# A decoder kernel on one core: the routed stage's norm and turning moved into the latent stage's loop, one router pass for all tiles, and its down matmuls put between gate and up matmuls

## Chip, core and metric

The kernel runs on one core of a Trainium2 chip. The metric is device time in microseconds (us), the median of several executions. One execution was also profiled; its rows are read below. TensorE (PE; its weight loads PEld), VectorE (DVE), ScalarE (ACT), GpSimd (POOL) and SyncE (SP, which issues plain DMAs) each work through a queue of their own in order, and wait for one another on semaphores.

## What is computed

A decoder of two layers on x (64 sequences of 64 tokens, 128 channels, float32), each layer with self-attention, cross-attention and a feed-forward part, and a layer norm ahead of each part. The part that matters here is the feed-forward of the first layer: a shared gated product for each token, and a routed one, in which each token goes to two of eight experts and each expert takes at most 640 tokens, in the order of the tokens.

```python
def _L0_ffn_ref(x, router_w, rg, ru, rd, sg, su, sd):
    ...
    capacity = max(int(CAP_FACTOR * T / E), 1)
    xf = x.reshape(T, h)
    xn = xf * jax.lax.rsqrt(jnp.mean(xf * xf, axis=-1, keepdims=True) + eps)
    logits = xn @ router_w.T
    probs = jax.nn.softmax(logits, axis=-1)
    topk_p, topk_i = jax.lax.top_k(probs, K)
    rw = topk_p / jnp.sum(topk_p, axis=-1, keepdims=True)
    ...
    order = jnp.argsort(~sel, axis=1, stable=True)
    dispatch = order[:, :capacity]
    ...
    xg = xf[dispatch]
    gate = jax.nn.silu(jnp.einsum('ech,ehi->eci', xg, rg))
    up = jnp.einsum('ech,ehi->eci', xg, ru)
    eout = jnp.einsum('eci,eih->ech', gate * up, rd)
    ...
    shared = jax.nn.silu(x @ sg) * (x @ su) @ sd
    return shared + SCALE * routed.reshape(b, s, h)
```

x here is the layer norm of the residual rows. A row that is normed has a mean square of var / (var + 1e-5), so the root mean square that the router needs follows from its variance and its reciprocal deviation.

## The kernel before

The 4096 tokens are 32 tiles of 128 rows. The residual stream X stays in SBUF through six stages: linear attention with its own experts, latent (cross) attention, the routed stage (`route_and_share`, then `run_experts`), causal attention, biased attention, and the top expert. Each stage is a block in which every engine has its own program; all engines meet at its end. Most loops run through `run_steps`: `lead` steps written out, a hardware loop over pairs of steps, and the last steps written out. `count(step, per, extra)` gives the semaphore value at a step.

The **latent stage** (`latent_attention`, L680) takes two tiles a step, 16 steps, 8 units a step; a unit s is four head pairs of one sequence. TensorE's queue in a step: `turn` of the probabilities of unit s - 2 (L813), `score` of unit s (L804), `attend` of unit s - 3 (L820), a `projection` of the next step (L793); at s = 3 and s = 7 the output projection `project` of 16 heads (L828) into the first half of OUT_BANK, and at s = 7 `turn_inputs` of the step after next. VectorE's queue: sum and reciprocal of unit s - 1 (L972, L974), maximum and subtraction of unit s (L979, L982), at s = 4 the addition to X (L987), and at s = 0 to 4 one part of `normed` for the step after next: statistics and normalizing of two tiles of the context C, of X, and of the normed X once more. The helpers are `norm_stats` (L136, VectorE), `norm_root` (L150, a power on GpSimd) and `norm_apply` (L156, VectorE). GpSimd's queue: the product of probabilities and reciprocal of unit s - 1 (L932), which `turn` waits for, and the powers.

The **routed stage** (`route_and_share`, L1020) takes groups of four tiles, 8 groups, through `run_steps`. TensorE's queue in a group: for f = 0 to 7 a gate and an up matmul of 512 columns (L1139, L1140) into three pairs of banks, with `reach(pe, mid_ready, ...)` ahead of each, so that a pair of banks is free; behind f = 4 the `ranks` (L1117: 28 matmuls of 8 columns, each two instructions); then `turn_rows` of the next group (L1100), `down` of two tiles (L1128), `logits` of the next group (L1107), `down` of the other two. ScalarE's queue: silu of each unit (L1177), the squares of the next group, the copy of its turned rows, and one exponential per group (L1169). VectorE's queue: the product `rt_mid` of each unit (L1300), behind f = 2 and 3 the norm of the next group, behind f = 5 `place_rows` (the slot of each row, some dozen small instructions), at the end `pick_experts` of the next group (some two dozen small instructions, L1228 to L1266), and the addition of the group's down product to X (L1318). GpSimd's queue: the power for the next group's norm, then eight scatters of 128 rows each into the slots in HBM (L1204), and only then the power for the next group's root mean square (L1193), which `pick_experts` waits for. At the end VectorE waits for all scatters. SP loads the weights of a later stage (`biased`, `top`, L1086, L1087) and of the first two experts at the beginning.

`run_experts` (L1330) begins by loading the rows of the first two experts (L1374); TensorE turns them (L1399), then gate and up (L1413) and down (L1423) per expert.

```python
for e in range(2):
    load_rows(e, e)
```

Of the kernel before, what the change touches and what calls it, by code (L numbers as in the profile page):

```python
# [14 lines left out]
F32 = mybir.dt.float32  # L15
# [6 lines left out]
P = 128  # L22
# [657 lines left out]
def latent_attention(nc, m):  # L680
# [15 lines left out]
    NORMS = 3  # L696
    with ExitStack() as ctx:
# [8 lines left out]
        cn = sb("cn", [P, 2, D])  # L706
# [13 lines left out]
        ln = NormSemaphores(sem, "ln")  # L720
        qk_folded = sem("qk_folded")
# [21 lines left out]
        x_added = sem("x_added")  # L743

# [9 lines left out]
        with nc.Block() as block:  # L754

            @block.tensor
            def _(pe):
# [13 lines left out]
                def turn_inputs(step):  # L771

                    pe.wait_ge(ln.normed, count(step, 2 * NORMS, 2 * NORMS))
                    reach(pe, kv_ready, count(step, 1, 0))
                    for n, src in enumerate((cn, lat)):
# [87 lines left out]
                run_steps(pe, STEPS, body)  # L863

            @block.scalar
            def _(act):
# [19 lines left out]

                def body(step, k, ahead):
                    for s in range(UNITS if ahead >= 0 else 4):
                        here, before = ahead >= 0, not is_first(step)
                        if here and s >= 2 or before and s < 2:  # L890
# [32 lines left out]
                run_steps(act, STEPS, body)  # L923

            @block.gpsimd
            def _(pool):
                def body(step, k, ahead):
                    for s in range(UNITS if ahead >= 0 else 1):
# [5 lines left out]
                        if ahead >= 2 and s in (0, 1, 3):  # L934
                            norm_root(pool, m, later(step, 2), ln, NORMS, (0, 1, None, 2)[s])

                for first in range(2):
                    for n in range(NORMS):
                        norm_root(pool, m, step_of(0, first), ln, NORMS, n)
                run_steps(pool, STEPS, body)  # L940

            @block.vector
            def _(dve):
                dve.wait_ge(m.loaded_ctx, 16)

                def normed(step, part):

                    def row(x):
                        return lambda t: x[:, bass.ds(count(step, 2, t), 1), :]

# [1804 lines left out]
```

## Time and profile before

| | us |
|---|---|
| median of 3 runs | 2164.33 (2161.73 to 2167.36) |
| profiled execution | 2161.7 |
| its span in the profile | 2159.9 |

TensorE is busy for 1957.4 us of the span (91%), VectorE for 1272.2 (59%), ScalarE for 912.1 (42%), GpSimd for 670.3 (31%). The stages follow one another: in the profile the linear stage ends at about 440 us, the latent one at 992.4, the routed one at 1257.7 with the first expert's turn, and the experts at about 1376. Such a page is read stage by stage: the share of busy time is a mean over stages with different limits.

### The profile page before, as it was taken

How to read it: one execution, taken by the hardware profiler on the slowest of the kernel's cores; microseconds unless marked ns; L12 is line 12 of the kernel's file. 1: busy time of each engine (PE TensorE's matmuls, PEld its weight loads, DVE VectorE, ACT ScalarE, POOL GpSimd, SP SyncE). 2: the span in 40 equal slices, each digit the busy share in tenths (PEclk: the TensorE clock that was granted, in tenths of full speed). 3: DMA queues.
4: the chain of work that ended last, by engine and by line, in shares of the span. 5: the costliest groups of instructions: out<-in, count | busy, mean ns of one | idle time of the engine just before them, and what ended most of it. 6: DMA issues, size and time to landing. Idle time of an engine off the chain costs nothing. (4 is left out here: it accounts for less than half of the span.)

```text
span 2159.9 us, 44771 instructions
## 1 busy us (share of the span) xinstructions
PE 1957.4 (91%) x17342; PEld 1423.7 (66%) x17342; DVE 1272.2 (59%) x3143; ACT 912.1 (42%) x1754; POOL 670.3 (31%) x758
## 2 busy tenths in 40 slices
PE   4999999989999999998889979579886999999878
PEld 2666666668888888885556567356664777777643
DVE  5666676466666666654443422157765777767767
ACT  1444344445555555553232223156651444444334
POOL 2111111123233333321333200256511444444436
PEclk8999999999999999998999889789998999999999
DMA  7000000000000000002000012201200000000001
GB/s 270 1 1 0 0 0 0 1 1 1 0 0 0 0 0 0 1 1 86 18 20 8 2 54 97 61 20 23 22 7 1 2 2 0 0 0 0 2 10 31
DMA packets 31327, 40.18 MB, mean 19 GB/s; under 512 B 5225, under 2 KB 25501, under 8 KB 30708
## 3 DMA queue, kind: packets, MB, share of 16 engines
q1 hardware_dynamic: 27124, 31.87, 4.4%
q0 software_dynamic: 4096, 6.83, 1.7%
q8 instruction: 73, 1.20, 0.2%
q14 instruction: 34, 0.28, 0.0%
HBM read 28.20 MB, written 12.06 MB: 19 GB/s over the span
## 5 line engine op out<-in xcount | busy, mean ns | idle before, releaser
L153 POOL TENSOR_TENSOR rstd<-var_eps,minus_half 128x2 f32<-128x2 f32 (+1 forms) x108 | 89.6, 829 | 458.1 <-DVE var_eps L147 455.9
L932 POOL TENSOR_TENSOR xa_probs<-xa_probs,xa_total 128x512 f32<-128x512 f32 x128 | 133.0, 1039 | 242.7 <-DVE xa_total L974 238.4
L979 DVE TENSOR_REDUCE xa_top<-ps 128x4 f32<-128x512 f32 x128 | 88.2, 689 | 118.3 <-PE ps L804 118.3
L477 ACT ACTIVATE la_hid<-ps,pack_moe 128x512 f32<-128x512 f32 x128 | 87.7, 687 | 144.9 <-PE ps L309 143.7
L897 ACT ACTIVATE xa_probs<-xa_probs 128x512 f32<-128x512 f32 x128 | 80.7, 631 | 158.4 <-DVE xa_probs L982 158.3
L2008 PE MATMUL ps<-ba_inT,pack_latent 128*128 128x256 f32 x512 | 141.2, 402 | 3.1 <-ACT ba_inT L2126 1.4
L793 PEld LDWEIGHTS ps<-xa_kvT,xa_qk_fold 128*128 128x128 f32 x512 | 96.5, 190 | 64.2 <-issue 38.5
L804 PE MATMUL ps<-xa_kvT,xa_qT 128*128 128x128 f32 x1024 | 135.2, 275 | 0.0
L820 PE MATMUL ps<-xa_probsT,xa_kv 128*128 128x512 f32 x256 | 133.0, 601 | 2.3 <-ACT xa_attnT L906 2.3
L309 PE MATMUL ps<-la_h2T,pack_moe 128*128 128x512 f32 x256 | 131.8, 629 | 0.4 <-ACT la_hid L477 0.4
L793 PE MATMUL ps<-xa_kvT,xa_qk_fold 128*128 128x256 f32 x512 | 130.7, 380 | 0.2 <-ACT xa_kvT L872 0.2
L322 PEld LDWEIGHTS ps<-pack_moe,la_hid 128*128 128x128 f32 x1024 | 119.4, 192 | 12.8 <-issue 12.0
L804 PEld LDWEIGHTS ps<-xa_kvT,xa_qT 128*128 128x128 f32 x1024 | 124.5, 192 | 0.1
L2201 POOL TENSOR_TENSOR ba_probs<-ba_probs,ba_total 128x512 f32<-128x512 f32 x64 | 66.7, 1042 | 179.8 <-DVE ba_total L2269 179.8
L322 PE MATMUL ps<-pack_moe,la_hid 128*128 128x128 f32 x1024 | 121.5, 276 | 0.0
L828 PEld LDWEIGHTS ps<-xa_vo_fold,xa_attnT 128*128 128x128 f32 x1024 | 118.2, 192 | 3.3 <-ACT xa_attnT L906 1.5
L828 PE MATMUL ps<-xa_vo_fold,xa_attnT 128*128 128x128 f32 x1024 | 119.6, 275 | 0.7 <-ACT xa_attnT L906 0.7
L972 DVE TENSOR_REDUCE xa_total<-xa_probs 128x4 f32<-128x512 f32 x128 | 87.5, 683 | 42.5 <-ACT xa_probs L897 42.5
L894 ACT ACTIVATE xa_probsT<-ps 128x512 f32<-128x512 f32 x128 | 76.7, 599 | 74.8 <-PE ps L813 74.8
L2008 PEld LDWEIGHTS ps<-ba_inT,pack_latent 128*128 128x128 f32 x512 | 89.6, 194 | 18.7 <-ACT ba_inT L2126 4.0
L2206 POOL TENSOR_TENSOR ba_probs<-ba_probs,ba_bias 128x512 f32<-128x512 f32 x64 | 81.3, 1271 | 53.0 <-DVE ba_probs L2275 50.9
L1139 PE MATMUL ps<-rt_xT,pack_shared 128*128 128x512 f32 x128 | 78.9, 702 | 20.0 <-DVE rt_mid L1300 20.0
(298 smaller groups left out, 4322.0 us busy)
## 6 DMA issues: line engine op xcount, KB each, us to landing
expert_weights<-experts_dram SPq DMA_DIRECT2D x8, 768.0 KB, 4.7
slot_rows<-zeros SPq DMA_DIRECT2D x1, 2560.0 KB
ex_rows<-slot_rows SPq DMA_DIRECT2D x8, 320.0 KB, 3.2
result_rows<-ex_result SPq DMA_DIRECT2D x8, 320.0 KB, 2.5
pack_moe<-moe_dram SPq DMA_DIRECT2D x1, 2312.0 KB
pack_latent<-latent_dram SPq DMA_DIRECT2D x1, 2050.0 KB, 19.9
pack_latent<-biased_dram SPq DMA_DIRECT2D x1, 2048.0 KB, 7.5
out_dram<-X SPq DMA_DIRECT2D x8, 256.0 KB, 2.3
```

Of the source, the lines that this page charges most:

```text
L153: pool.tensor_tensor(m.rstd[:, 0:tiles], m.var_eps[:, 0:tiles], m.minus_half[:, 0:tiles], ALU.pow).then_inc(sem.rstd, 1)
L309: pe.matmul(HIDDEN[n % 2], w["w1"][:, n // F0, n % F0, :], h2T[:], start=True, stop=True)\
L322: mm = pe.matmul(out, hid[:, n % 2, f, P * t:P * t + P], w["w2"][:, n, f, :], start=(f == 0), stop=(f == F0 - 1))
L477: act.activation(hid[:, n // F0 % 2, n % F0, :], HIDDEN[n % 2], ACT.Silu, bias=w["b1"][:, n:n + 1]).then_inc(hid_ready, 1)
L793: mm = pe.matmul(bank(PROJ_BANK + n % 2)[:, NS * a:NS * a + NS], qk_fold[:, 2 * n + a, :], kvT[:, k, :, SEQ:], start=True, stop=True)
L804: mm = pe.matmul(bank(u % 2)[:, KEYS * n:KEYS * n + KEYS], qT[:, k, seq, head:head + 2, :].rearrange("p a q -> p (a q)"), kvT[:, k, seq, : ...
L820: pe.matmul(bank(ATTN_BANK), kv[:, k, seq, :], probsT[:, u % 2, :], start=True, stop=True)\
L828: mm = pe.matmul(bank(OUT_BANK)[:, P * t:P * t + P], attnT[:, t, h, :], vo_fold[:, h, :], start=(h == 0), stop=(h == H - 1))
L932: pool.tensor_tensor(probs[:, u % 4], probs[:, u % 4], over(total[:, u % 4], 2, KEYS), ALU.mult).then_inc(probs_ready, 1)
L972: dve.tensor_reduce(total[:, u % 4], probs[:, u % 4], AX.X, ALU.add).then_inc(sum_ready, 1)
L979: dve.tensor_reduce(top[:, s % 4], scores, AX.X, ALU.max).then_inc(top_ready, 1)
L2008: mm = pe.matmul(proj_bank(n)[:, NS * h:NS * h + NS], (w["bq"], w["bk"])[n // 4][:, P * hp:P * hp + P], inT[:, n // 4, :], start=True, sto ...
```

## The change

What it does, part by part:

- In the latent loop a step now also norms the two tiles of X whose sum was finished (the "share" rows, of the step two back: LAG), together with the context tiles of the step after next: `joint` makes one pass of four tiles (PAIR) of what was the first part of `normed`. TensorE turns the two share tiles at s = 5 into the unused half of OUT_BANK, ScalarE copies them out at s = 6, and GpSimd keeps the normed and the turned rows at s = 7 in two arrays for all 32 tiles (`share_rows`, in the space of the first stage's weights, and `turned_rows`). VectorE notes variance and reciprocal deviation. The loop has three steps written out ahead (LEAD) instead of one. The last step but one is turned in the tail, at s = 0; the last two tiles are left to the routed stage.
- In the routed stage everything is written out without a loop: 64 units n = 8g + f. The rows are there already. Behind unit 2 the last two tiles are turned, behind unit 4 come the logits of all 32 tiles, behind the first unit of group 2 the ranks of all tiles in two matmuls of 256 columns. The router runs once for all tiles, in small pieces behind the products of units 1 to 22, with another way to find the two largest (maximum, compare, left-most of equals), and a scan over the tiles in place of a running count.
- `down` of group g - 1 stands between the units of group g, one tile behind every second unit, with two buffers of products. `add_shared(g)` stands behind the first product of group g + 2.
- All 64 scatters follow each other on GpSimd behind unit 22's piece of the router. SP waits for them and loads the rows of the first two experts there, still in the routed stage.
- The load of the top weights moves to the start of the causal stage, since its space now holds `share_rows`.

The diff, cut to its core:

```diff
@@ latent_attention
-    NORMS = 3
+    NORMS = 2
+    PAIR = 4
+    LEAD = 3
+    LAG = 2
...
+                def turn_share(share, out):
+                    pe.wait_ge(lnc.normed, count(share, PAIR, PAIR * (LAG + 3)))
+                    for t in range(2):
+                        mm = pe.transpose(out[:, P * t:P * t + P], cs[:, 2 + t, :], w["ident"][:])
+                    mm.then_inc(share_turned, 1)
+
                 def body(step, k, ahead):
+                    share = later(step, -LAG)
                     for s in range(UNITS if ahead >= 0 else 4):
                         here, before = ahead >= 0, not is_first(step)
+                        if s == 0 and not here:
+                            turn_share(share, bank(IN_BANK))
...
+                        if s == 5 and exists(share):
+
+                            pe.wait_ge(x_added, count(share, 1, LAG))
+                            turn_share(share, bank(OUT_BANK)[:, NS:])
                         if s == 7 and ahead >= 2:
                             turn_inputs(later(step, 2))
                         if s == 7:
+                            if exists(share):
+                                pe.wait_ge(shareT_ready, count(share, 1, 1))
                             project(step, 0)
...
+                def keep(share):
+
+                    pool.wait_ge(shareT_ready, count(share, 1, 1))
+                    reach(pool, keep_begun, count(share, 1, 0))
+                    pool.tensor_tensor(m.pool_spare[:, 0, :], m.minus_half[:], m.minus_half[:], ALU.add).then_inc(keep_begun, 1)
+                    at = bass.ds(count(share, 2, 0), 2)
+                    pool.tensor_copy(m.share_rows[:, at, :], cs[:, 2:4, :]).then_inc(share_kept, 1)
+                    pool.tensor_copy(m.turned_rows[:, at, :], shareT[:]).then_inc(share_kept, 1)
...
+                    if part == 0:
+                        if exists(share):
+                            dve.wait_ge(x_added, count(share, 1, 1))
+                        norm_stats(dve, m, step, tile, lnc, 1, 0, PAIR)
+                    else:
...
+                        norm_apply(dve, m, step, tile, lambda t: cs[:, t, :], lnc, 1, 0, PAIR)
+                        if exists(share):
+                            at = bass.ds(count(share, 2, 0), 2)
+                            dve.tensor_copy(m.share_var[:, at], m.mean_var[:, 2:4, 1]).then_inc(noted, 1)
+                            dve.tensor_copy(m.share_rstd[:, at], m.rstd[:, 2:4]).then_inc(noted, 1)
...
+                        if s < 2:
+                            joint(later(step, 2), s)
                         if ahead >= 2 and s < 5:
                             normed(later(step, 2), s)
@@ route_and_share
+                sp.wait_ge(scattered, 16 * 2 * T)
+                for e in range(2):
+                    load_rows(sp, m, e, e)
...
+                for g in range(GROUPS):
                     for f in range(FS):
...
+                        gate_up(g, f)
+                        if g == 0 and f == 2:
+                            turn_last()
+                        if g == 0 and f == 4:
+                            logits()
+                        if g >= 1 and f % 2:
+                            down(g - 1, f // 2)
+                        if g == 2 and f == 0:
+                            ranks()
+                for t in range(GT):
+                    down(GROUPS - 1, t)
...
+                    if n == 6:
+                        act.wait_ge(routed, BELOW)
+                        act.activation(prob[:], prob[:], ACT.Exp).then_inc(exp_ready, 1)
...
+                pool.wait_ge(routed, PLACED)
+                for j in range(2):
+                    for t in range(T):
                         pool.indirect_dma_start(
...
+                for n in range(UNITS):
+                    shared(n)
...
+                    if 17 <= n < 23:
+                        place(n - 17)
+                    if n >= 2 * FS and n % FS == 0:
+                        add_shared(n // FS - 2)
+                for g in range(GROUPS - 2, GROUPS):
+                    add_shared(g)
@@ causal_attention
+                sp.dma_start(m.top_weights[:], m.dram["top"]).then_inc(m.loaded_top, 16)
                 sp.wait_ge(offsets_copied, 1)
```

## Rows read from the trace of the kernel before

**Rows 1.** Stretches: span, busy per engine (instructions), TensorE's mean granted clock, DMA

```profile
462.66:982.20 519.54, 512.79 (x3369) 426.75 (x3368) 337.37 (x863) 286.75 (x545) 162.26 (x170) 1.00 0.00 0
...
992.40:1257.70 265.30, 228.66 (x1089) 151.02 (x1089) 105.75 (x504) 71.00 (x159) 81.05 (x89) 0.89 0.09 30
1257.70:1380.00 122.30, 113.80 (x617) 89.62 (x618) 31.64 (x66) 39.22 (x80) 0.00 (x0) 0.97 0.22 77
```

**Rows 2.** Lines, 992.4 to 1257.7: count; busy, mean ns; idle before, releaser

```profile
L1139 PE MATMUL ps<-rt_xT,pack_shared 128*128 128x512 f32 x128 | 78.9, 702 | 20.0 <-DVE rt_mid L1300 20.0
...
L1204 POOL DMA_INDIRECT slot_rows<-rt_xn,rt_slot_index x64 | 62.9, 982 | 21.5 <-issue 21.5
L1128 PE MATMUL ps<-pack_shared,rt_mid 128*128 128x128 f32 x512 | 60.3, 276 | 0.0
...
L1300 DVE TENSOR_TENSOR rt_mid<-ps,rt_silu 128x512 f32<-128x512 f32 x64 | 42.8, 687 | 59.3 <-ACT rt_silu L1177 58.7
L1177 ACT ACTIVATE rt_silu<-ps 128x512 f32<-128x512 f32 x64 | 36.7, 598 | 100.7 <-PE ps L1140 100.6
...
L1117 PE MATMUL ps<-rt_mask,pack_constants 128*128 128x8 f32 x160 | 24.1, 266 | 0.0
```

**Rows 3.** Timeline of TensorE, routed stage: start, us, engine, line, count

```profile
1050.73 1.02 PE L1140 MATMUL ps<-rt_xT,pack_shared 128*128 128x512 f32 x2
1051.59 0.60 PE L1100 MATMUL ps<-pack_constants,rt_xn 128*128 128x128 f32 x4
1052.03 3.74 PE L1128 MATMUL ps<-pack_shared,rt_mid 128*128 128x128 f32 x32
1055.60 0.96 PE L1107 MATMUL ps<-pack_shared,rt_xT 128*128 128x8 f32 x8
```

**Rows 4.** Timeline of TensorE, one group on [idle before]

```profile
1068.57 1.29 PE L1139 MATMUL ps<-rt_xT,pack_shared 128*128 128x512 f32 x2 [3.18 <-DVE rt_mid L1300]
...
1077.42 2.06 PE L1139 MATMUL ps<-rt_xT,pack_shared 128*128 128x512 f32 x2
```

**Rows 5.** Timeline of one latent step, units 0 to 2, all engines

```profile
857.62 0.47 DVE L140 BATCH_NORM_STATS2 bn<-C 128x6 f32 x2
...
858.66 0.70 POOL L153 TENSOR_TENSOR rstd<-var_eps,minus_half 128x2 f32<-128x2 f32 x1 [5.31 <-DVE var_eps L147]
...
860.70 0.59 DVE L160 TENSOR_SCALAR xa_cn<-C,mean_var,rstd 128x128 f32 x2
...
863.06 1.04 POOL L932 TENSOR_TENSOR xa_probs<-xa_probs,xa_total 128x512 f32<-128x512 f32 x1
...
864.15 0.42 PEld L813 LDWEIGHTS ps<-pack_constants,xa_probs 128*128 128x128 f32 x4 [0.51 <-POOL xa_probs L932]
```

**Rows 6.** Timeline, end of the latent stage and start of the routed one

```profile
982.19 0.60 PE L813 MATMUL ps<-pack_constants,xa_probs 128*128 128x128 f32 x4
...
993.22 0.87 DVE L140 BATCH_NORM_STATS2 bn<-X 128x6 f32<-128x128 f32 x4 [0.82 <-DVEq L754]
...
994.86 1.01 POOL L153 TENSOR_TENSOR rstd<-var_eps,minus_half 128x4 f32<-128x4 f32 x1 [1.90 <-DVE var_eps L147]
995.90 1.12 DVE L160 TENSOR_SCALAR rt_xn<-X,mean_var,rstd 128x128 f32<-128x128 f32 x4 [1.19 <-POOL rstd L153]
```

**Rows 7.** Timeline, end of the routed stage

```profile
1247.82 0.97 POOL L1204 DMA_INDIRECT slot_rows<-rt_xn,rt_slot_index  x1 [0.30 <-issue]
1254.31 0.95 SPq L1374 DMA_DIRECT2D ex_rows<-slot_rows  x2
...
1257.67 1.33 PE L1399 MATMUL ps<-pack_constants,ex_rows 128*128 128x128 f32 x5 [11.19 <-DMA ex_rows<-slot_rows]
```

**Rows 8.** Lines of GpSimd by form, whole span: a copy of 128x256

```profile
L2184 POOL COPY ba_rows<-C 128x256 f32 x10 | 6.0, 598 | 0.0
```

**Rows 9.** Timeline, start of the latent stage

```profile
448.19 0.69 PE L777 MATMUL ps<-pack_constants,xa_cn 128*128 128x128 f32 x2 [3.55 <-DVE xa_lat L160]
```

**Rows 10.** The page's DMA issues: count, KB each, us to landing

```profile
expert_weights<-experts_dram SPq DMA_DIRECT2D x8, 768.0 KB, 4.7
```

More of the change, by code:

```diff
@@ L885, in copy, with share_rows @@
                         .then_inc(q_ready, 1)
+                def share_rows(share, turned):
+                    act.wait_ge(share_turned, count(share, 1, 1))
+                    reach(act, share_kept, count(share, 2, 0))
+                    act.activation(shareT[:], tiles_of(turned[:, 0:NS]), ACT.Copy).then_inc(shareT_ready, 1)
                 def body(step, k, ahead):
+                    share = later(step, -LAG)
                     for s in range(UNITS if ahead >= 0 else 4):
                         here, before = ahead >= 0, not is_first(step)
+                        if s == 1 and not here:
+                            share_rows(share, bank(IN_BANK))
+                        if s == 6 and exists(share):
+                            share_rows(share, bank(OUT_BANK)[:, NS:])
                         if here and s >= 2 or before and s < 2:
@@ L1108, in logits @@
+                def logits():
+                    pe.wait_ge(last_ready, 1)
+                    for t in range(T):
+                        mm = pe.matmul(bank(ROUTE_BANK)[:, E1 * t:E1 * t + E1], m.turned_rows[:, t, :], w["router"][:],
                                        start=True, stop=True)
                     mm.then_inc(logits_done, 1)
-                def ranks(g):
-                    pe.wait_ge(routed, count(g, ROUTE, 20))
-                    for t in range(GT + 1):
-                        out = bank(ROUTE_BANK)[:, RANKS][:, E1 * t:E1 * t + E1]
-                        for s in range(min(t + 1, GT)):
-                            mm = pe.matmul(out, (w["earlier"] if s == t else w["ones"])[:], mask[:, s, :],
-                                           start=(s == 0), stop=(s == min(t, GT - 1)))
-                    mm.then_inc(rank_done, 1)
@@ L1121, in down, with ranks @@
-                def down(g, tiles):
-                    for t in tiles:
-                        for f in range(FS):
-                            if t == 0:
-                                if f == 0:
-                                    reach(pe, shared_added, count(g, 1, 0))
-                                pe.wait_ge(mid_ready, count(g, FS, f + 1))
-                            mm = pe.matmul(bank(DOWN_BANK)[:, P * t:P * t + P], mid[:, f, P * t:P * t + P], w["sd"][:, f, :],
-                                           start=(f == 0), stop=(f == FS - 1))
+                def ranks():
+                    pe.wait_ge(routed, CHOSEN)
+                    pe.matmul(bank(ROUTE_BANK)[:, 0:E1 * T], w["earlier"][:], flat(mask[:]), start=True, stop=True)
+                    pe.matmul(bank(ROUTE_BANK)[:, E1 * T:], w["ones"][:], flat(mask[:]), start=True, stop=True)\
+                        .then_inc(rank_done, 1)
@@ L1167, in exp @@
-                def exp(a):
-                    act.wait_ge(routed, count(a, ROUTE, 3))
-                    act.activation(prob[:], prob[:], ACT.Exp).then_inc(exp_ready, 1)
-                def body(g, k, ahead):
-                    if ahead < 0:
-                        return
-                    for f in range(FS):
-                        act.wait_ge(gate_up_done, count(g, FS, f + 1))
-                        reach(act, mid_ready, count(g, FS, f - 2))
-                        act.activation(silu[:, f % 3, :], bank(GATE_BANK + 2 * (f % 3)), ACT.Silu).then_inc(silu_ready, 1)
-                        if f == 5 and ahead >= 1:
-                            squares(later(g, 1), 1 - k)
-                    if ahead >= 1:
-                        rows(later(g, 1))
-                        exp(later(g, 1))
@@ new lines, in shared, with add_shared @@
+                def shared(n):
+                    g, f = n // FS, n % FS
+                    dve.wait_ge(silu_ready, n + 1)
+                    if f == 0:
+                        reach(dve, shared_done, g - 1)
+                    dve.tensor_tensor(mid[:, g % 2, f, :], bank(UP_BANK + 2 * (n % 3)), silu[:, n % 3, :], ALU.mult)\
+                        .then_inc(mid_ready, 1)
+                def add_shared(g):
+                    dve.wait_ge(shared_done, g + 1)
+                    rows = m.X[:, GT * g:GT * g + GT, :]
+                    dve.tensor_tensor(rows, tiles_of(bank(DOWN_BANK)), rows, ALU.add).then_inc(shared_added, 1)
```

460 lines of the change are left out of this document (241 added, 219 removed).

## The prediction

> **What bounds the kernel now.** I read the stretches first, one per stage, then the lines of the routed stage, then TensorE's order of work inside one group of it, then one step of the latent stage. In the stretches [rows 1] the latent stage is TensorE's: 512.8 of 519.5 us busy at full clock. The routed stage is not: 228.7 of 265.3 us, and its mean granted clock is 0.89, so a fifth of it ran at the lower level (1.2 GHz). Its lines [rows 2] name what stands between TensorE and its work: 20.0 us of idle ahead of the gate matmul, all for the product `rt_mid`, and matmuls of 8 columns (`rt_mask`) that keep it busy for 24.1 us and more. The waits come once per group: `pick_experts` of the next group stands on VectorE ahead of the next group's first products, and it waits for the power that GpSimd computes only behind the group's eight scatters.
>
> The pace of full-clock work is read from start to start [rows 3]: a gate or up matmul (two instructions) 1051.59 - 1050.73 = 0.86 us, so a unit (gate and up of one f) 1.72; 32 instructions of the down product 1055.60 - 1052.03 = 3.57; four turns 0.44; eight logits instructions 0.81. After an idle of 3.18 us the gate matmul takes 1.29 and after the rank matmuls 2.06, where the up matmul of the same shape takes 1.02 at full clock [rows 3, 4]. At the stage's end the last scatter is issued at 1247.82, the rows are asked for at 1254.31 and TensorE starts at 1257.67 [rows 7], 11.2 us idle.
>
> **The routed stage after, as a sum.** It begins where the last X is added, 992.4, and I count to the first expert's turn.
> - Gate and up: 64 units x 1.72 = 110.0. They no longer wait for norm, turning or logits: all but the last two tiles are turned already, so the first unit starts about 0.6 us after 992.4 (VectorE's own first instruction came 0.8 after it, 993.22 [rows 6]).
> - Down: 512 instructions at 3.57 per 32 = 57.1. One tile's eight stand behind every second unit, so a pair of units takes 3.44 + 1.79 = 5.23.
> - Logits: 32 tiles, 64 instructions at 0.81 per eight = 6.5, in one block in the first group. Ranks: two matmuls of 256 columns, half a gate matmul each, 0.9 in place of 160 instructions and more. Turns of the last two tiles: 0.2.
> - A new wait: `add_shared(g)` is queued on VectorE behind the product of the first unit of group g + 2, and the next down product waits for it. After that unit TensorE has only one unit (1.72) to do, while silu 0.60, product 0.69 and add 0.69 (a 128x512 instruction like the product) make 1.98 and some hops [rows 2]. I take 0.45 each, seven times: 3. Bounds 0 and 7 x 0.7 = 5.
> - The clock: the rank stretch of about 3 us was followed by half speed in some groups [rows 4]. The logits block is twice as long and of the same small columns. If it falls to the lower level half way, the rest takes 3 us longer, and the units behind some 2 more. I take 5; bounds 0 and 10.
> - The end: the last add 0.7 and the change of stage 0.6, 1.3 in place of the 11.2 idle.
>
> That is 0.6 + 110.0 + 57.1 + 6.5 + 0.9 + 0.2 + 3 + 5 + 1.3 = 184.6, against 265.3: **-80.7**. The first expert then meets a TensorE that has just worked. In the expert stretch the mean clock is 0.97 over 122.3 us, so at most 0.03 x 122.3 = 3.7 us were lost to the lower level; I take 2.5 of it back.
>
> What has to hide in it: the router on VectorE, some 40 instructions of at most 256 columns (two of 512) spread over 23 units, at most two or three per unit. Even at the 0.69 of a 512-column product, two beside the unit's own product are 2.1 us, under the 2.61 of a unit, and three buffers of products lie between. Without that cover each unit's excess is paid once, some 5 us in all. The single exponential on ScalarE makes the next silu wait for two table changes, inside the same three buffers. The scatters now start only when all slots are known, behind unit 22: 23 x 1.72 + 7 x 1.79 + 6.5 + 5 + 3 = 66 us into the stage. 64 of them, each 0.98 busy and 0.34 idle [rows 2], take 84 us, to 150; with the 9.9 us that lay between the last scatter and TensorE's start [rows 7] the rows are there at 160, and TensorE works until 183. The 23 us between are the margin.
>
> **The latent stage pays for it.** GpSimd, ScalarE and VectorE get work, TensorE two turns per step (0.22). ScalarE's copy of 128x256 falls between two of its own and GpSimd's two copies (0.6 at most each [rows 8]) behind a multiply whose successor comes about 3 us later; I put them at nothing, and if that cover is gone they cost up to 1.2 per step. VectorE is different. In a step the probability product of unit 1 ends at 863.06 + 1.04 = 864.10, and TensorE's turn of it starts at 864.15 [rows 5]: no slack, although VectorE is only 65% busy over the stage [rows 1]. Ahead of that product the change puts: statistics of four tiles in place of two, which reach GpSimd's power in 994.86 - 993.22 = 1.64 instead of 858.66 - 857.62 = 1.04, some 0.55 of it VectorE's; four normalizing instructions, 1.12, in place of two, 0.59 [rows 5, 6]; two copies of two columns, which I put at 0.15 together (not below nothing, and not above the 0.47 of two statistics). That is 0.55 + 0.53 + 0.15 = 1.23 on the path of every step, and with the turns 1.45. The power of four columns is 0.31 longer than of two [rows 5, 6], but by then VectorE is later than it. What is late next is the output projection of the step before, 3.6 us of matmuls behind which the units catch up, so nothing carries over to the next step.
> - 16 steps x 1.45 = 23.2 (the last two without the step's own norm, but at the same price). Lower bound: the turns alone, 16 x 0.22 = 3.5; upper: with the copies on the path, 16 x 2.65 = 42.
> - The first two passes have no cover: TensorE stood 3.55 us for them before its first turn [rows 9]. 0.55 + 0.31 + 0.53 = 1.4 each: 2.8 (0 to 2.8).
> - The tail: before its two last probability turns TensorE now waits for the turn of the share rows, which waits for VectorE's statistics, GpSimd's multiply of 1.04 and power of 1.01, and four normalizing instructions. Before, the turn started at 982.19, right behind the projection [rows 6]. The statistics, the power and the normalizing, 1.64 + 1.01 + 1.12, are 3.8 us and hops; an estimate from the order is that one of them runs beside the projection. So 3 late, and 1 more for a lower clock behind the gap: 4 (2 to 6).
>
> Latent: 23.2 + 2.8 + 4 = **+30.0**.
>
> The load of the last stage's weights moves from 993 to the start of the causal stage, behind nothing and ahead of the bias stores on SP; a transfer of its size lands in 4.7 us [rows 10], beside gathers that TensorE waits for. 0 to 4; I take 0.5, since the stage's eight first gathers are issued over more than that.
>
> **A rule against the change.** The multiply on GpSimd keeps 1.04 beside VectorE's work [rows 5], and the scatters a mean of 0.98 beside the products [rows 2]. The Trainium skill, SBUF — State Buffer, section Who interferes with whom, says that VectorE in a two-port mode (a tensor_scalar can enter one) and GpSimd exclude each other from the shared port for a whole instruction. By the row the four normalizing instructions cost what they cost at 995.90. If they are held behind a multiply, the step grows by up to 1.04, 16 steps by 17 us, and the sum ends 17 higher.
>
> **Sum.** The profiled execution took 2161.7 (span 2159.9 and 1.8 around it). 2161.7 - 80.7 - 2.5 + 30.0 + 0.5 = 2109.0. The median of the runs, 2164.3, lies 2.6 above that execution, so I forecast 2112.
>
> **Rivals.**
> - The latent additions hide. For it: VectorE idles a third of that stage. Against it: the turn that starts 0.05 after its product. Then only turns and tail remain, 3.5 + 4 in place of 30: 2089. Chance 0.13.
> - The latent additions cost double, by GpSimd's copies ahead of a multiply or by the held port: 16 to 25 us more, 2128 to 2137. For it: a stage with no slack on its chain; against it: GpSimd is busy for 31% there [rows 1]. Chance 0.17.
> - Slower: the scatters. Place: GpSimd, behind unit 22; 64 without a pause, where before eight at a time had half a group to drain. Price: each us above 1.32 of pitch adds 64 us; the first 0.36 is paid by the margin of 23 us. From a pitch of 2.6 on the kernel is slower than before: 66 + 166 + 10 = 242, 57 more than 184.6, where 53 are gained. For it: nothing seen beyond eight in a row; against it: those eight keep their pitch to the last. At a pitch of 3: 66 + 192 + 10 = 268, so 2195. Chance 0.04.
> - The order changes but TensorE stays at the lower level for much of the routed stage: 20 us more, 2132. Against it: no gap longer than 1 us is left in my sum. Chance 0.06.
> - The forecast, 2095 to 2125: 0.60.
>
> The range that leaves out no more than 2 in 10 goes from 2089, the latent additions hidden, to 2138, doubled: 2088 to 2138. A change of 0.3%, 6.5 us, is about what a measurement of this kernel can tell from none. Faster 0.94, same 0.02, slower 0.04.
>
> **What would show it.** In the profile after: the stretch from the last X to the first expert's turn near 185 us, with the gate line's wait for `rt_mid` gone and a wait of the down matmul for the add, about 0.4 each; rank matmuls in two pairs; the last scatter 20 us or more ahead of the last down product; a latent loop some 23 us longer than 519.5, lost at the turns of units 0 and 1 of a step; a wait of the turn of the share rows in the tail. Wrong would be a routed stage whose end waits for rows, or a latent stage that grew by under 10 or over 45 us.

## The result and the profile after

The changed kernel takes **2113.52 us** (median of 8 runs, 2108.57 to 2117.3) against 2164.50 of the kernel before in the same comparison: a ratio of 0.9765 (95% interval 0.9748 to 0.9781), 51 us less. The forecast was 2112. One of the eight executions of the kernel before took 6745.21 us, for a reason that no run shows; without it their median is 2164.33. The changed kernel's profiled execution took 2116.24 us with a span of 2114.5; before, 2161.7 and 2159.9, so the two spans differ by 45.4.

First the stretches, the view of [rows 1]: span, busy time per engine, TensorE's granted clock, DMA share. They are the latent loop, its tail, the routed stretch from the last X to the first expert's turn, and the experts up to the first work of the causal stage.

```profile
468.39:1009.02 540.63, 519.25 (x3396) 428.68 (x3394) 359.23 (x1013) 290.89 (x559) 180.06 (x214) 1.00 0.00 1
1009.02:1023.02 14.00, 9.69 (x49) 6.11 (x48) 1.69 (x7) 3.24 (x6) 1.88 (x4) 0.88 0.00 0
1023.02:1209.17 186.15, 182.08 (x839) 117.15 (x839) 63.47 (x117) 42.66 (x69) 68.53 (x67) 0.97 0.11 38
1209.17:1329.10 119.93, 112.43 (x616) 88.86 (x617) 31.47 (x64) 39.27 (x80) 0.00 (x0) 0.98 0.24 78
```

TensorE is now busy for 182.1 of 186.2 us in the routed stage, and in the latent loop idle for 21.4 instead of 6.8. Stretch by stretch, between the same events in both traces (a turn is the transposing of a tile by TensorE):

| stretch | before | after | difference | forecast |
|---|---|---|---|---|
| start to VectorE's first latent statistics | 441.0 | 443.6 | +2.6 | 0 |
| to the first score | 21.7 | 24.8 | +3.2 | +2.8 |
| latent loop, to the end of the last projection in it | 519.5 | 540.6 | +21.1 | +23.2 |
| tail, to the last addition to X | 10.2 | 14.0 | +3.8 | +4.0 |
| routed, to the first expert's turn | 265.3 | 186.2 | -79.1 | -80.7 |
| experts, to the start of the last down product | 112.4 | 110.3 | -2.1 | -2.5 |
| to the first turn of the causal stage | 32.2 | 30.9 | -1.2 | +0.5 |
| to the end | 757.6 | 764.1 | +6.4 | 0 |

The lines of the routed stretch, the view of [rows 2]: count; busy, mean ns; idle before it and what ended it.

```profile
L1211 PE MATMUL ps<-turned_rows,pack_shared 128*128 128x512 f32 x128 | 67.2, 607 | 1.0 <-PEq L768 1.0
L1212 PE MATMUL ps<-turned_rows,pack_shared 128*128 128x512 f32 x128 | 66.3, 599 | 0.0
L1221 PE MATMUL ps<-pack_shared,rt_mid 128*128 128x128 f32 x512 | 62.5, 276 | 2.3 <-DVE X L1389 2.3
L1265 POOL DMA_INDIRECT slot_rows<-pack_moe,rt_slot_index x64 | 62.3, 973 | 74.7 <-DVE pair_slots L1376 55.5 <-issue 19.2
...
L1196 PE MATMUL ps<-pack_shared,turned_rows 128*128 128x8 f32 x64 | 9.8, 296 | 0.0
...
L1203 PE MATMUL ps<-rt_mask,pack_later_constants 128*128 128x256 f32 x2 | 0.6, 379 | 0.0
```

Three lines of the same view of the kernel before, beside those of [rows 2]:

```profile
L1140 PE MATMUL ps<-rt_xT,pack_shared 128*128 128x512 f32 x128 | 75.0, 671 | 0.0
...
L1117 PE MATMUL ps<-rt_mask,pack_later_constants 128*128 128x8 f32 x64 | 11.1, 246 | 0.0
...
L1100 PE MATMUL ps<-pack_constants,rt_xn 128*128 128x128 f32 x32 | 5.3, 292 | 5.2 <-DVE rt_xn L160 5.2
```

The waits are the smaller part of the 79.1 us. TensorE's idle time fell from 36.6 to 4.1 (20.0 for `rt_mid` and 5.2 for the normed rows are gone, and 1.3 is left of the 11.2 at the end), its busy time from 228.7 to 182.1. The ranks are the largest item of work that went: their two lines took 24.1 and 11.1, two lines of 0.6 are left. Gate and up, the same number of instructions, take 67.2 and 66.3 where they took 78.9 and 75.0, at a mean granted clock of 0.97 instead of 0.89. (Matmuls overlap, so the busy times of lines do not add up to the engine's.)

What is left is the wait of the down matmuls for the addition to X, 2.3 us in six waits, and the logits: 9.8 us where eight instructions took 0.81 at full clock [rows 3]. They stand in one block, and the clock falls inside it: the granted clock is 1.00 from 1032.43 to 1035, 0.50 (the lower level) from 1038 to the block's end at 1042.04, 0.52 over the three matmuls behind it and 1.00 again from 1047.13. TensorE's timeline there:

```profile
1032.43 9.76 PE L1196 MATMUL ps<-pack_shared,turned_rows 128*128 128x8 f32 x64
1042.04 2.05 PE L1211 MATMUL ps<-turned_rows,pack_shared 128*128 128x512 f32 x2
1043.89 1.92 PE L1212 MATMUL ps<-turned_rows,pack_shared 128*128 128x512 f32 x2
1045.60 1.70 PE L1211 MATMUL ps<-turned_rows,pack_shared 128*128 128x512 f32 x2
1047.13 1.02 PE L1212 MATMUL ps<-turned_rows,pack_shared 128*128 128x512 f32 x2
```

The block takes 1042.04 - 1032.43 = 9.6 instead of 6.5, and the three matmuls behind it 5.1 instead of 2.6: 5.6 lost.

The end of the stage, GpSimd, SP and TensorE (the view of [rows 7]):

```profile
1172.02 0.97 POOL L1265 DMA_INDIRECT slot_rows<-pack_moe,rt_slot_index  x1 [0.30 <-issue]
1174.16 0.95 SPq L1100 DMA_DIRECT2D expert_rows<-slot_rows  x2
1200.48 7.41 PE L1221 MATMUL ps<-pack_shared,rt_mid 128*128 128x128 f32 x64 [0.79 <-DVE X L1389]
1209.17 0.74 PE L1486 MATMUL ps<-pack_constants,expert_rows 128*128 128x128 f32 x5 [1.28 <-PEq L1171]
1210.70 10.57 PE L1500 MATMUL ps<-ex_xT,expert_weights 128*128 128x320 f32 x32 [0.79 <-ACT ex_xT L1522]
```

The rows are asked for at 1174.16 and, at the 3.0 us that such a load takes on the page of the profile, are there at about 1177; TensorE wants them at 1209.17. So 32 us are to spare. The first expert's 32 instructions take 10.57 although TensorE had worked up to 1207.9 (10.92 before; the second expert's take 8.78).

One step of the latent loop, units 0 and 1, all engines (the view of [rows 5]):

```profile
880.69 1.01 POOL L153 TENSOR_TENSOR rstd<-var_eps,minus_half 128x4 f32<-128x4 f32 x1 [5.83 <-DVE var_eps L147]
...
881.23 0.18 DVE L1052 RECIPROCAL xa_total<-xa_total 128x4 f32<-128x4 f32 x1
...
881.66 1.04 POOL L981 TENSOR_TENSOR xa_probs<-xa_probs,xa_total 128x512 f32<-128x512 f32 x1
...
882.73 0.60 DVE L160 TENSOR_SCALAR xa_cs<-C,mean_var,rstd 128x128 f32 x2
...
882.76 0.66 PE L828 MATMUL ps<-pack_constants,xa_probs 128*128 128x128 f32 x4 [0.29 <-POOL xa_probs L981]
...
883.24 0.60 DVE L160 TENSOR_SCALAR xa_cs<-X,mean_var,rstd 128x128 f32 x2
...
884.78 0.68 DVE L1050 TENSOR_REDUCE xa_total<-xa_probs 128x4 f32<-128x512 f32 x1
...
886.84 0.66 PE L828 MATMUL ps<-pack_constants,xa_probs 128*128 128x128 f32 x4 [0.77 <-POOL xa_probs L981]
```

TensorE's turns of units 0 and 1 wait for the product, 0.29 and 0.77. Unit 0's product starts right behind the power of four columns (881.70), not behind the reciprocal (881.41). Unit 1's sum (884.78) stands behind four normalizing instructions, two copies and the statistics of X, though its exponential was done at 883.48. Measured by the starts of the two projections in this step and the next (872.62, 890.16, 907.04, against 851.11, 867.48, 884.14 before), a step grew from 33.03 to 34.42: 0.46 up to unit 0's turn, 0.72 up to unit 1's and 0.22 of TensorE's own two turns in the second half.

The tail (the view of [rows 6]):

```profile
1005.29 3.73 PE L843 MATMUL ps<-xa_vo_fold,xa_attnT 128*128 128x128 f32 x32
1011.40 0.44 PE L850 MATMUL ps<-pack_constants,xa_cs 128*128 128x128 f32 x2 [2.38 <-DVE xa_cs L160]
...
1013.13 1.06 PE L828 MATMUL ps<-pack_constants,xa_probs 128*128 128x128 f32 x4
1014.11 2.05 PE L835 MATMUL ps<-xa_probsT,xa_kv 128*128 128x512 f32 x2
```

The turn of the share rows waits 2.38 with the last probabilities queued behind it, and the matmuls behind that gap run at the lower level (granted clock 0.50 from 1013.0 to 1016.2).

### The profile page after: what moved, and what is told of

Read it like the earlier page. It is cut to its first block and busy times, and to the rows that moved or that the text cites. A ratio compares the mean times of both kernels' runs of the same rounds, so it can differ in the third digit from the quotient of the medians.

```text
span 2114.5 us, 43785 instructions
## 1 busy us (share of the span) xinstructions
PE 1925.9 (91%) x17122; PEld 1397.6 (66%) x17122; DVE 1255.1 (59%) x2924; ACT 888.8 (42%) x1679; POOL 678.7 (32%) x784
## 5 line engine op out<-in xcount | busy, mean ns | idle before, releaser
L153 POOL TENSOR_TENSOR rstd<-var_eps,minus_half 128x4 f32<-128x4 f32 (+1 forms) x104 | 90.3, 868 | 431.3 <-DVE var_eps L147 383.6
L937 ACT ACTIVATE xa_probs<-xa_probs 128x512 f32<-128x512 f32 x128 | 80.7, 631 | 175.2 <-DVE xa_probs L1060 175.1
L1383 DVE TENSOR_TENSOR rt_mid<-ps,rt_silu 128x512 f32<-128x512 f32 x64 | 44.2, 691 | 113.1 <-ACT rt_silu L1245 113.0
```

The lines of the kernel that those rows point to most:

```text
L153: pool.tensor_tensor(m.rstd[:, 0:tiles], m.var_eps[:, 0:tiles], m.minus_half[:, 0:tiles], ALU.pow).then_inc(sem.rstd, 1)
```

## The experiments

Each is an edit of the changed kernel. Stretches are between the same events as in the table.

**The joint pass moved.** Its statistics go behind the subtraction of unit 7, where TensorE does the output projection; its normalizing goes behind the sum of unit 7, and GpSimd's power of it ahead of the product of unit 7.

```diff
@@ latent_attention, GpSimd
+                        if s == 0:
+                            norm_root(pool, m, later(step, 2), lnc, 1, 0, PAIR)
                         if s >= 1 or not is_first(step):
...
-                        if s == 0:
-                            norm_root(pool, m, later(step, 2), lnc, 1, 0, PAIR)
@@ latent_attention, VectorE
                             dve.reciprocal(total[:, u % 4], total[:, u % 4]).then_inc(inverse_ready, 1)
+                        if s == 0:
+                            joint(later(step, 2), 1)
                         if here:
...
-                        if s < 2:
-                            joint(later(step, 2), s)
+                        if s == 7:
+                            joint(later(step, 3), 0)
...
+                joint(step_of(0, 2), 0)
                 run_steps(dve, STEPS, body, lead=LEAD)
```

> The joint pass moves on VectorE: its statistics behind the subtraction of unit 7 (while TensorE does the output projection), its four normalizing instructions and the two notes behind the sum of unit 7, ahead of the maximum of unit 0. Nothing else changes. Theory (the latent stage grew because this pass stands ahead of the probabilities of units 0 and 1): the two waits of 0.46 and 0.72 us per step ahead of the turns of units 0 and 1 vanish; the loop from first score to last projection, 540.6 us in the kernel after the change, falls by 16 x 1.18 = 19 to about 522 (519 to 526), the kernel to about 2095. Rival (the growth is in TensorE's own turns, in GpSimd's copies or in contention between engines): the loop stays above 535. Third case: the place behind the projection isn't free, and a wait of like size stands at the turn of unit 7 or of unit 0.

2084.47 us, ratio to before 0.9621 (0.9596 to 0.9647); the changed kernel has 0.9765. The loop's stretch, and what TensorE's turns of probabilities (with their weight loads) wait for in the loop from 500 to 960, first here, then in the kernel after and the kernel before:

```profile
466.99:983.31 516.32, 511.21 (x3395) 430.91 (x3394) 371.40 (x1009) 290.95 (x559) 180.72 (x215) 1.00 0.00 1
```

```profile
  POOL xa_probs L983: 1.6, 2
```

```profile
  POOL xa_probs L981: 39.1, 55
```

```profile
  POOL xa_probs L932: 8.3, 15
```

The loop falls by 24.3 to 516.3, with all the added work still in it; it is even 3.2 shorter than before the change, because the norm of the context tiles alone had already made TensorE wait there (8.3, both queues counted). A step is 917.84 - 885.17 = 32.67, all of it TensorE's work. The theory holds, and its price was low (519 to 526 was said of the loop): it counted the 1.18 by which a step had grown at units 0 and 1, and the waits that the kernel before had there went as well. The tail is shorter too, 11.9 instead of 14.0. The edit moves VectorE's pass and GpSimd's power together, so it doesn't tell their shares apart.

This run also shows a cost that the other kernels avoid by their order. In the new place the first two normalizing instructions meet GpSimd's multiply:

```profile
887.16 1.04 POOL L983 TENSOR_TENSOR xa_probs<-xa_probs,xa_total 128x512 f32<-128x512 f32 x1
887.33 1.21 DVE L160 TENSOR_SCALAR xa_cs<-C,mean_var,rstd 128x128 f32<-128x128 f32 x2 [0.32 <-POOL rstd L153]
888.46 0.59 DVE L160 TENSOR_SCALAR xa_cs<-X,mean_var,rstd 128x128 f32<-128x128 f32 x2
```

The pair takes 1.21 instead of 0.59 and ends only after the multiply does (888.20). It is so in each of the 16 steps: the first instruction of the pass starts beside the multiply, takes 583 to 1055 ns and ends 0.08 us after it. Over the loop, minimum, median and maximum of such an instruction (ns), here and in the kernel after:

```profile
L160 DVE TENSOR_SCALAR xa_cs<-C,mean_var,rstd x30: 333/461/1055, 495.1 to 953.5; 128x128 f32 x20, 128x128 f32<-128x128 f32 x10
```

```profile
L160 DVE TENSOR_SCALAR xa_cs<-C,mean_var,rstd x30: 335/340/344, 504.6 to 985.1; 128x128 f32 x20, 128x128 f32<-128x128 f32 x10
```

**GpSimd's copies doubled.**

```diff
                     pool.tensor_copy(m.turned_rows[:, at, :], shareT[:]).then_inc(share_kept, 1)
+                    pool.tensor_copy(again[:, 0], cs[:, 2:4, :]).then_inc(again_done, 1)
+                    pool.tensor_copy(again[:, 1], shareT[:]).then_inc(again_done, 1)
```

> GpSimd keeps the normed and the turned rows twice in each step, the second time in an unused array: two copies of 0.40 us more per step, 14 steps in the loop. Theory (the copies lie behind the multiply of unit 6 and under the output projection, and cost nothing): the loop stays at 540.6, 0 to 2 us more. Rival (GpSimd's copies are ahead of a multiply that TensorE waits for): 14 x 0.75 = 10 us more.

```profile
466.58:1007.73 541.15, 519.90 (x3395) 429.57 (x3394) 359.26 (x1013) 290.55 (x559) 189.29 (x242) 1.00 0.00 1
```

GpSimd is busy for 9.2 us more, the loop 0.5 longer. The copies, 0.40 each, are hidden. The single run took 2107.28 us, 6 less than the median of the changed kernel, with more work in it: so much lies between single executions.

**The down matmuls in one block.**

```diff
-                        if g >= 1 and f % 2:
-                            down(g - 1, f // 2)
+                        if g >= 1 and f == 1:
+                            for t in range(GT):
+                                down(g - 1, t)
```

> The down matmuls of a group of four tiles stand in one block behind the second unit of the next group, in place of one tile behind every second unit. Theory (the gain came from taking norm, turning and router off the path; the order of the down matmuls brought little): the routed stretch from the last X to the first expert's turn, 186.2 us, becomes 186 to 191, since pieces of the router on VectorE then have 1.72 us per unit in place of 2.6. Rival (the interleave is what keeps TensorE from waiting for the products): the gate matmuls wait again, 1 to 2.5 us per group, 8 to 20 us more.

2112.56 us, ratio 0.9755 (0.9734 to 0.9776): not to be told from the changed kernel. The routed stretch is 189.0, and its lines tell why:

```profile
L1221 PE MATMUL ps<-pack_shared,rt_mid 128*128 128x128 f32 x512 | 59.1, 276 | 3.5 <-DVE X L1390 3.5
L1196 PE MATMUL ps<-pack_shared,turned_rows 128*128 128x8 f32 x64 | 11.5, 324 | 0.0
```

Of the 2.9 more, 1.7 lie in the logits block, where the clock fell earlier in this execution, and 1.2 in the wait for the addition, which ahead of the last down product is 2.0 instead of 0.8. No gate matmul waits for a product. The interleave, undone by itself, is worth about 1 us of the 79. What is left belongs to the norm and the turning done beforehand, to the single router pass and to the down product that stands a group later, which this run keeps; these were not undone one by one.

**Each scatter made twice.**

```diff
-                for j in range(2):
+                for n, j in enumerate((0, 1, 0, 1)):
+                    if n == 2:
+                        pool.wait_ge(scattered, 16 * 2 * T)
...
-                sp.wait_ge(scattered, 16 * 2 * T)
+                sp.wait_ge(scattered, 16 * 4 * T)
```

> All 64 scatters are made a second time, behind the landing of the first 64. Theory (the scatters run at 1.28 us from start to start beside TensorE, from 68.5 us into the routed stretch, with some 31 us to spare at its end): the first 64 end at 150, some 2 us until they have landed, 64 more take 82, rows 5 later: the first expert's turn at 239 in place of 186, 53 us more, and the kernel near 2166, slower than before the change by a little; TensorE's work up to the last down product is not touched. Rival (a queue of 128 slows down, or the transfers disturb TensorE's operands): a pitch that grows along the row, or a last down product more than 2 us later.

2168.7 us, one run. The stretches up to the last down product and from there to the first expert's turn, and the end in the timeline:

```profile
1025.13:1209.97 184.84, 182.05 (x838) 117.74 (x838) 62.73 (x117) 42.66 (x69) 93.84 (x93) 0.97 0.12 42
1209.97:1265.50 55.53, 0.01 (x2) 0.01 (x1) 0.69 (x1) 0.00 (x0) 37.00 (x38) 0.55 0.11 35
```

```profile
1260.33 0.97 POOL L1267 DMA_INDIRECT slot_rows<-pack_moe,rt_slot_index  x1 [0.30 <-issue]
...
1262.47 0.95 SPq L1100 DMA_DIRECT2D expert_rows<-slot_rows  x2
...
1265.50 1.33 PE L1488 MATMUL ps<-pack_constants,expert_rows 128*128 128x128 f32 x5 [55.52 <-DMA expert_rows<-slot_rows]
```

The stage is 240.4 long (239 expected), the pitch (from the issue of one scatter to that of the next) stays 1.28 to the last one, and TensorE's work ends where it ended in the kernel after (184.8 against 184.9). So the scatters hide up to the margin and cost their full time beyond it; with twice of them the gain of the whole change is gone in this execution.

**The logits spread over six units.** The last two tiles are turned into the other half of the bank.

```diff
+                        if g == 0 and f <= 5:
+                            logits(f)
                         if g == 0 and f == 2:
                             turn_last()
-                        if g == 0 and f == 4:
-                            logits()
```

> The logits of all 32 tiles no longer stand in one block behind unit 4: six tiles at most stand behind each of the units 0 to 5. In the kernel after the change the block takes 9.6 us where 6.5 are its work at full clock, and the three matmuls behind it 2.5 more than theirs, 5.6 in all. Theory (a long run of 8-column matmuls is what the lower level follows): the granted clock stays at 1.00 through the first units, and the routed stretch goes from 186.2 to about 180.6 (180 to 182). Rival (the lower level comes with the start of the stage or with matmuls of 8 columns in any portion): the stretch stays at 185 to 187, with the loss in another place.

```profile
1021.89:1203.02 181.13, 177.06 (x839) 113.67 (x839) 63.44 (x118) 42.75 (x69) 68.58 (x67) 1.00 0.11 39
```

```profile
L1197 PE MATMUL ps<-pack_shared,turned_rows 128*128 128x8 f32 x64 | 7.5, 248 | 0.0
```

The granted clock is 1.00 over the stretch, the logits take 7.5 instead of 9.8, and the stretch is 5.0 shorter. The kernel's 2105.55 us, ratio 0.9742 (0.9711 to 0.9773), has an interval that still overlaps that of the changed kernel. In all seven executions profiled with the logits in one block (8.7 to 11.5 us) the matmul behind it starts at the lower level (2.05 for two instructions); in both with portions of twelve instructions none does. The portions also stand earlier in the stage; the two were not tried apart.

**The addition earlier, the last down product in a bank of its own.**

```diff
                 for n in range(UNITS):
+                    if n >= 2 * FS and n % FS == 0:
+                        add_shared(n // FS - 2)
                     shared(n)
...
-                    if n >= 2 * FS and n % FS == 0:
-                        add_shared(n // FS - 2)
...
-                        reach(pe, shared_added, g)
+                        reach(pe, shared_added, g if g < GROUPS - 1 else g - 1)
...
-                        mm = pe.matmul(bank(DOWN_BANK)[:, P * t:P * t + P], mid[:, g % 2, f, P * t:P * t + P], w["sd"][:, f, :],
+                        mm = pe.matmul(bank(DOWN_BANK if g < GROUPS - 1 else ROUTE_BANK)[:, P * t:P * t + P], mid[:, g % 2, f, P * t:P * t + P], w["sd"][:, f, :],
```

> The addition of a group's down product to X stands ahead of the product of the first unit of group g + 2 on VectorE instead of behind it, and the last group's down product goes into the router's bank, so that it waits for no addition. Theory: the seven waits of the down matmuls (six seen, 2.3 us together, the last 0.79) go, and no gate wait takes their place: the routed stretch is 183.9 in place of 186.2. The first expert's 32 gate and up instructions take 10.6 us in the kernel after the change, 8.8 at full clock: if the lower level there follows three idle gaps within 10 us (0.79, 1.28, 0.79), two are left and it may stay at full clock, 1.8 us less; if the change of stage alone (1.28 and 0.79) is enough, it stays above 10.

```profile
L1221 PE MATMUL ps<-pack_shared,rt_mid 128*128 128x128 f32 x512 | 61.7, 275 | 0.0
```

```profile
1208.78 8.88 PE L1500 MATMUL ps<-ex_xT,expert_weights 128*128 128x320 f32 x32 [0.79 <-ACT ex_xT L1522]
```

The down matmuls wait no more, and the routed stretch is 182.3, 3.9 shorter where 2.3 was said: a wait costs more than the idle time that the profile puts to it. From start to start against the kernel after, the first five waits cost 0.56 each (0.45 ahead of the down matmuls, 0.11 in them) and the last 1.05. The clock has no part in it: the logits block took 0.84 longer in this execution and the matmuls behind it 0.88 less. The first expert's 32 instructions run at full clock, 8.88, and so they do (8.88) in the last run below, which has this edit too. That doesn't settle the question: with the wait still there they did so in the runs with doubled copies and with the down block, and did not (10.57, 10.53, 10.57, 10.57) in the kernel after and in those with the moved pass, the spread logits and both ends.

**Both ends of the latent stage.** The first four passes, which have no share rows, take two tiles, and the tail turns the share rows later.

```diff
-                        if s == 0 and not here:
-                            turn_share(share, bank(IN_BANK))
...
+                        if s == 2 and not here:
+                            turn_share(share, bank(IN_BANK))
...
-                        norm_stats(dve, m, step, tile, lnc, 1, 0, PAIR)
+                        norm_stats(dve, m, step, tile, lnc, 1, 0, PAIR, joined(step))
```

> Both ends of the latent stage: the passes of the first four steps, which have no share rows yet, take two tiles instead of four, and in the tail the share rows are turned behind the probabilities of the last units instead of ahead of them. Theory: the stretch from VectorE's first statistics to the first score, 24.8 us (21.65 before the change), falls to about 22, two passes in the loop by 1.2 each, and the tail from the last projection of the loop to the last addition to X, 14.0 (10.2 before), to about 11: 8 us in all. Rival (the tail waits for something else, or the first passes for TensorE's clock): under 3 us.

2098.24 us, one run. The stretch to the first score is 21.9 (24.8 in the kernel after), the loop 538.7 (540.6), the tail 10.0 (14.0): 8.8 in all, and both ends are back at what they were before the change (21.7 and 10.2).

**All of it together.**

> The moved joint pass of the first experiment together with the spread logits, the earlier addition with the last down product in the router's bank, and both ends of the latent stage. Theory (the terms lie in different stretches, so they add): 2084.5 of the first experiment - 5.6 - 2.3 - 6 (two passes in the loop are hidden there anyway) = about 2071 (2066 to 2076). Rival (gaps that go leave TensorE at the lower level elsewhere, or the parts hide one another): above 2078.

**2068.44 us** (2065.22 to 2069.87), ratio to before 0.9562 (0.9533 to 0.9592): 45 us faster than the changed kernel and 96 faster than the one before. The loop and the routed stretch:

```profile
462.89:978.28 515.39, 510.29 (x3398) 430.04 (x3397) 370.14 (x999) 290.92 (x559) 180.13 (x215) 1.00 0.00 1
988.32:1165.59 177.27, 175.46 (x839) 114.01 (x839) 63.99 (x118) 42.76 (x69) 68.61 (x67) 1.00 0.12 40
```

The terms lie in different stretches and add: 515.4 + 177.3 is 34.1 less than 540.6 + 186.2, and the two ends give 7.0. In the whole latent stage, from the first statistics to the last X, the moved norm then costs nothing: 547.2, against 551.4 before the change and 579.4 after it.

## Why the prediction came out near, and the step that failed

- **The bound.** The gate matmul's wait for `rt_mid` was named as what stood between TensorE and its work; it is gone, and the routed stretch is 186.2 where the sum said 184.6. It is 20.0 of the 79.1, though; the rank matmuls, which the prediction named beside it, took more. Start 0.53 (0.6) and end 1.28 (1.3) stand as forecast. The clock took 5.6 (5). The new wait shows 2.3 of idle in six places where 3 in seven was said, but taking it away gave back 3.9. These two terms make 1.5 of the 1.6 by which the sum is short.
- **The latent stage.** +28.1 against +30.0. The place is the one named, the turns of units 0 and 1, and the run that moves the pass and its power shows it: the waits go, the work stays. One clause was wrong: "by then VectorE is later than it" of the power. At unit 0 the multiply starts right behind the power, 0.25 later than its sum would allow, so part of the 0.46 there is GpSimd's. A whole step came out at 1.39 where 1.45 was said.
- **What was put at nothing** on GpSimd stayed there: the doubled copies cost 0.5 us in the loop. ScalarE's copy, put at nothing too, was not tried by itself.
- **The tail** waits at the turn of the share rows, 3.8 against 4, and turning them later gives it all back.
- **The scatters** were said to leave 23 us; they left 32. They ended 150.0 into the stage, as the sum said, but by two misses that cancel: they began at 68.5 instead of 66, and their pitch was 1.28 instead of 1.32. The difference lies behind them: the rows came 4 us after the last scatter's end where 9.9 was allowed, and TensorE wants them at 186 where the margin was counted to 183. The rival's rule, that beyond the margin each scatter costs its time, held with twice the scatters: 240.4 against 239.
- **The step that failed** is the warm start: "The first expert then meets a TensorE that has just worked", 2.5 us. The sum itself had put 1.3 us of idle ahead of it. Its first turn ran at full clock, but behind the two gaps of the change of stage (1.28 and 0.79) the granted clock fell (in stretches of 2 us from 1208: 1.00, 0.70, 0.50, 0.95); from its turn to its down product the first expert took 12.5 instead of 13.4, 0.9 less, and of the rest of the 2.1 that the experts gained 0.8 came from their waits for weights (2.5 before, 1.7 after). Other executions of the same order do get it (10.8, with the doubled copies and with the down block). Which one it is hangs on something these runs don't show.
- **The load of the top weights** cost nothing: TensorE's first turn of the causal stage comes 1.2 earlier, not 0.5 later.
- **The rule of the Trainium skill** (SBUF — State Buffer, section Who interferes with whom) was set aside for the row, and the sum was right to do so, but for a reason it didn't have. In the kernel after, none of the normalizing instructions runs beside a multiply for more than 0.07 us: they start as it ends, or later (335 to 344 ns). Where the moved pass puts them beside one, they are held until it ends, up to 1055 ns, which agrees with the rule; there the hold costs nothing, since it lies under the projection.
- **What lies outside the sum**: +9.0 in code that the change doesn't touch, at the start (+2.6) and behind the causal stage's first turn (+6.4). Most of that is this one execution: from the first expert's turn to the end it took 905.3, the kernel before 902.2, the eight profiled edits 897.6 to 901.6. The medians differ by 51.0, the sum of the terms was 52.7. That 2112 came within 1.5 us of the median is luck in part: the terms miss by up to 2 us in both directions, and the 2.6 by which the median before lay above the profiled execution was added, where the median after lies 2.7 below it.

## What to carry to other kernels

Work that is moved onto an engine with idle time isn't hidden by the idle time: find the unit of the loop whose chain has slack (here where TensorE does something long between a unit's score and its turn) and put it there; the 21 us by which the loop had grown, and 3 more, were given back by moving three calls. Behind a change that takes waits off the path, the next terms are small and additive (a clock that falls in a block of small matmuls, a read that stands behind the wrong product, a turn ahead of ready work), and the new profile names each of them.

## What the runs showed of the hardware that was not expected

- A normalizing instruction on VectorE (340 ns) beside a multiply on GpSimd ends only when the multiply does: 583 to 1055 ns, 0.08 us behind it, in 16 steps out of 16. The two engines worked on different data.
- 64 matmul instructions of 8 columns in a row, without a gap, were followed by the lower clock in seven executions out of seven; the same 64 in portions of at most twelve, between gate and up matmuls, in none of two.
- Waits of TensorE for the addition that show as 2.3 us of idle cost 3.9 when they were taken away: a wait is priced from start to start, not by the idle column.
- The same instructions at the same place behind the same gaps, the first expert's, run partly at the lower level in some executions and not in others: 10.57 or 8.88. Unchanged stretches of a kernel differ by up to 3 us at the start and 8 us at the end between executions, so a term of that size has to be read from its own stretch, not from the total.
